# Causal attention in a kernel of eight layers: fp32 scores on 32-row tiles instead of bf16 scores on copied rows

## The chip, the cores and the metric

The kernel runs on one core of one Trainium2 chip. The metric is the time of one execution on that core in microseconds. TensorE (PE in the profile) multiplies matrices and writes to PSUM, VectorE (DVE) reduces and combines, ScalarE (ACT) copies and takes exponentials, GpSimd (POOL) fills and adds, and SyncE (SP) issues most transfers (DMA). The engines run by themselves and wait for one another by semaphores.

## The reference

The input is eight sequences of 512 tokens with 128 features. Each goes through eight residual layers: a linear attention with a feed-forward part, a mixture of low-rank experts, a causal attention, the mixture again, a memory layer, an adapted linear layer, an attention whose scores go through a small network, and the adapted linear layer again. The change is in the third. What it computes, with 16 heads of 8 features:

```
qkv = x @ qkv_w.T + qkv_b
q, k, v = ...                       # 16 heads x 512 tokens x 8 features
q = q * cos + rotate_half(q) * sin  # and k the same
scores = einsum('bhsd,bhtd->bhst', q, k) * (1 / sqrt(8))
scores = where(later token, lowest float, scores)
probs = softmax(scores, axis=-1)
out = einsum('bhst,bhtd->bhsd', probs, v) ...
out = out @ proj_w.T + proj_b
```

## The kernel before

All five engines run a loop over the eight sequences, each with its own list of work written out by hand, so the order on an engine is the order of the code. P is 128, T is 512 tokens, TT is the 4 blocks of 128 tokens. PS is PSUM with 8 banks of 512 fp32 columns. A matmul of the code in fp32 is two MATMUL records in the trace; a matmul in bf16 is one, and so is a transpose.

The causal attention of one sequence goes so:

- TensorE projects q, k, their rotated forms (L1204) and v (L1209, L1210). VectorE applies the rotary tables (L890, L891, L893); ScalarE copies v to SBUF (L566).
- The scores are to have fp32 accuracy but are computed in bf16. So VectorE splits q and k each into three bf16 parts (L895 to L900), and 24 transfers lay the six products of parts out as 48 contraction rows for each head: 14 by SyncE and 10 by GpSimd (`spread`, L323). The rows of two heads share the 128 partitions, and k is zero where the other head's rows are, so each matmul contracts over all 128 rows. GpSimd clears both buffers ahead of that (L434 and its neighbours).
- For each of the 4 query blocks ib and 16 heads the scores are computed twice. `scores` (L1219) makes queries x keys for the row maximum; a matmul with the identity adds the causal mask on the diagonal block (L1221), and VectorE reduces (L905). `scores_T` (L1236) makes keys x queries, with a mask matmul again (L1238), and ScalarE takes the exponential from PSUM (L590).
- The negative maxima of a query block are split into three bf16 parts (L912 to L918), transposed by TensorE (L1227), copied (L572) and put by two transfers into three more rows of q (L351), so that `scores_T` has them subtracted.
- The value product `times_v` (L1248) takes four heads at a time, each in its own 32 columns of the array. ScalarE copies the result (L578), TensorE transposes it (L1257), VectorE divides by the row sum (L925, L926).
- At the end the attention output is transposed (L1286), copied (L593) and multiplied with the output weights (L1291, L1292); VectorE adds the residual (L786).

`scores` runs 28 (MAX_AHEAD) ahead of `scores_T`, so maxima and exponentials of different heads are worked on at the same time. `scores` has three PSUM banks, `scores_T` two, the value product two.

Ahead of the loop the weights are loaded and tables are made (`setup` on VectorE).

## Time and profile before

| | us |
|---|---|
| three timed runs | 5023.82, 5024.61, 5030.14 (median 5024.61) |
| the profiled execution's own time | 5025.02 |
| its span | 5023.2 |
| PE busy | 3716.6 (74%) |
| DVE busy | 2361.2 (47%) |
| ACT busy | 1707.2 (34%) |
| POOL busy | 979.8 (20%) |

A share of busy time is a mean over stages that have different limits. PEclk is the clock that TensorE was granted, as a share of 2.4 GHz; it has two levels, 1.00 and 0.50 (2.4 and 1.2 GHz), and a number between them is a mean over time. Matmuls are pipelined: a record's duration holds the way through the array besides the time in which columns stream, so the rate is read from several records in a row.

One sequence takes about 624 us. The rows below are of the second sequence, whose causal attention stands at 773 to 862 us.

### The profile page before, as it was taken

What the parts mean: (1) busy time and instruction counts of PE and PEld (TensorE: products, weight loads), DVE (VectorE), ACT (ScalarE), POOL (GpSimd) and SP (SyncE); (2) the same over time, 40 slices, a digit from 0 to 9 for tenths busy, and PEclk for the clock granted to TensorE, in tenths of its full rate; (3) what the DMA queues carried; (4) which work ended last, traced back from release to release, by engine and by line L of the source; (5) the groups of instructions that cost most, each with busy time, mean ns of one, the idle gap of its engine ahead of it and who ended that gap; (6) DMA issues with size and microseconds to landing.
All of it is one profiled execution on the core that took longest, in us unless ns stands there. A gap on an engine that the chain in (4) does not pass through costs nothing.

```text
span 5023.2 us, 60096 instructions
## 1 busy us (share of the span) xinstructions
PE 3716.6 (74%) x21712; PEld 1988.8 (40%) x21712; DVE 2361.2 (47%) x6344; ACT 1707.2 (34%) x3857; POOL 979.8 (20%) x1385
## 2 busy tenths in 40 slices
PE   4778766787677876678767787677776687766877
PEld 2434344343443434433344334443344433334333
DVE  4464534645346443464434644346444454344553
ACT  1224412254122541225412344123541235312353
POOL 1032110321103211032110321104211041110411
PEclk8778877788777787778867889678886788867888
DMA  2101100011000210002100021000110001100011
GB/s 91 14 0 35 38 26 14 0 38 35 26 14 0 41 32 26 14 0 42 31 26 14 1 41 33 24 14 4 39 33 24 14 6 37 33 27 10 6 37 33
DMA packets 94049, 122.16 MB, mean 24 GB/s; under 512 B 22049, under 2 KB 86561, under 8 KB 92322
## 3 DMA queue, kind: packets, MB, share of 16 engines
q1 hardware_dynamic: 89890, 112.72, 10.3%
q0 software_dynamic: 3840, 5.27, 0.6%
q8 instruction: 190, 3.11, 0.3%
q14 instruction: 129, 1.06, 0.1%
HBM read 31.57 MB, written 2.10 MB: 7 GB/s over the span
## 4 chain that ended last, share of the span: by engine, by line
PE 46%; DVE 14%; issue 12%; SPq 11%; ACT 7%; DMA 6%; POOL 3%; POOLq 0%; DVEq 0%; ACTq 0%
SPq L363 10%; PE banks L1383 3%; PE banks L1448 3%; PE banks L1404 3%; PE banks L1195 3%; PE banks L1362 2%; PE banks L1363 2%; PE banks L1420 2%; DMA arena<-mixed_scores 2%; PE banks L1189 2%; DMA e_values<-arena 2%; DMA mixed_scores<-arena 2%; PE banks L1248 2%; PE banks L1236 1%; PE banks L1104 1%
## 5 line engine op out<-in xcount | busy, mean ns | idle before, releaser
L656 ACT ACTIVATE e_hidden<-e_hidden 128x448 f32<-128x448 f32 (+15 forms) x512 | 335.3, 658 | 643.5 <-DVE e_hidden L1008 643.3
L416 POOL TENSOR_TENSOR rstd<-var_plus_eps,constants 128x4 f32<-128x4 f32 x80 | 81.5, 1019 | 2094.6 <-DVE var_plus_eps L766 2094.6
L1008 DVE TENSOR_TENSOR e_hidden<-banks,e_hidden_table 128x448 f32<-128x448 f32 (+15 forms) x512 | 366.8, 721 | 150.1 <-PE banks L1404 148.7
L1420 PE MATMUL banks<-e_hidden,weights_e 128*64 128x32 f32 (+15 forms) x2048 | 397.3, 474 | 45.7 <-ACT e_hidden L656 45.7
L486 POOL TENSOR_TENSOR arena<-arena,weights_e 128x160 f32<-128x160 f32 (+7 forms) x256 | 199.1, 780 | 831.3 <-PE banks L1404 831.2
L1404 PE MATMUL banks<-arena,weights_e 32*64 32x192 f32 (+7 forms) x2048 | 228.3, 525 | 137.7 <-DMA arena<-mixed_scores 125.9
L1048 DVE TENSOR_TENSOR x<-banks,x 128x128 f32<-128x128 f32 x32 | 9.3, 292 | 605.6 <-PE banks L1455 605.6
L1104 PE MATMUL banks<-weights_a,x_normed 128*128 128x128 f32 x256 | 78.9, 460 | 285.7 <-DVE x_normed L770 285.7
L1219 PE MATMUL banks<-e_values,mixed_scores 128*128 128x512 bf16 (+3 forms) x512 | 159.1, 329 | 160.6 <-DMA e_values<-arena 152.5
L905 DVE TENSOR_REDUCE row_max<-banks 128x1 f32<-128x512 f32 (+3 forms) x512 | 215.1, 485 | 131.5 <-PE banks L1221 129.1
L529 ACT ACTIVATE x_normed_feature<-banks 128x256 f32<-128x256 f32 x144 | 53.1, 380 | 620.2 <-PE banks L1104 613.4
L590 ACT ACTIVATE arena<-banks 128x512 f32<-128x512 f32 (+3 forms) x512 | 213.4, 438 | 133.9 <-PE banks L1238 122.4
L486 POOL TENSOR_TENSOR mixed_scores<-mixed_scores,weights_e 128x32 f32<-128x32 f32 (+7 forms) x256 | 140.9, 553 | 568.9 <-PE banks L1404 568.9
L1420 PEld LDWEIGHTS banks<-e_hidden,weights_e 128*64 128x64 f32 x2048 | 116.8, 156 | 314.3 <-ACT e_hidden L656 180.1
L1383 PE MATMUL banks<-arena 64*128 64x384 f32 (+3 forms) x1024 | 221.0, 556 | 23.0 <-POOL arena L468 8.8
L1404 PE MATMUL banks<-mixed_scores,weights_e 32*64 32x64 f32 (+7 forms) x2048 | 176.2, 427 | 82.3 <-DMA mixed_scores<-arena 66.4
L1022 DVE CUSTOM_DVE_ANT_0 arena<-banks,arena 128x160 f32<-128x160 f32 (+7 forms) x256 | 130.1, 508 | 213.8 <-PE banks L1420 205.7
L1436 PE MATMUL banks<-weights_a,arena 128*128 128x128 f32 x768 | 158.0, 363 | 81.2 <-DVE arena L1037 48.8
L1448 PE MATMUL banks<-mixed_scores,e_values 128*64 128x128 f32 x1536 | 183.4, 401 | 6.6 <-ACT mixed_scores L666 6.6
L786 DVE TENSOR_TENSOR x<-banks,x 128x256 f32<-128x256 f32 x96 | 40.7, 424 | 312.3 <-PE banks L1196 162.0
L468 POOL TENSOR_TENSOR arena<-tmp 128x512 f32<-128x512 f32 x128 | 162.7, 1271 | 117.9 <-DVE tmp L998 117.9
L1022 DVE CUSTOM_DVE_ANT_0 mixed_scores<-banks,mixed_scores 128x32 f32<-128x32 f32 (+7 forms) x256 | 96.0, 375 | 173.9 <-PE banks L1420 161.6
(280 smaller groups left out, 7826.9 us busy)
## 6 DMA issues: line engine op xcount, KB each, us to landing
mixed_scores<-w_proj_dram SPq DMA_DIRECT2D x8, 2560.0 KB, 9.8
arena<-mixed_scores SPq DMA_DIRECT2D x32, 256.0 KB
arena<-mixed_scores SPq DMA_DIRECT2D x32, 240.0 KB
arena<-mixed_scores SPq DMA_DIRECT2D x32, 224.0 KB
arena<-mixed_scores SPq DMA_DIRECT2D x32, 208.0 KB
mixed_scores<-arena SPq DMA_DIRECT2D x32, 192.0 KB
mixed_scores<-arena SPq DMA_DIRECT2D x32, 176.0 KB
mixed_scores<-arena SPq DMA_DIRECT2D x80, 64.0 KB
```

Of the source, the lines that this page charges most:

```text
L363: sp.dma_start(mixed(ib, g, 0, n), raw_scores(ib)[QROWS * g:QROWS * (g + 1), :, 0:n]).then_inc(e_dma[g // 4], 16)
L468: nc.gpsimd.tensor_tensor(dst[:, n // 2, :], pair[:, 0, :], pair[:, 1, :], ALU.add).then_inc(e_add, 1)
L486: nc.gpsimd.tensor_tensor(f, f, e_bias_table[:, table_at(ib, g):table_at(ib, g) + w], ALU.add).then_inc(e_fk, 1)
L590: A(b_pT[:, n % 8, 0:w], PS[:, 4 + n % 2, 0:w], ACT.Exp, scale=B_SCALE).then_inc(b_exp, 1)
L656: A(hid, hid, ACT.Gelu).then_inc(e_gelu, 1)
L905: V_.tensor_reduce(mx[:, h:h + 1], PS[:, n % 3, 0:P * (ib + 1)], AX.X, ALU.max).then_inc(b_max, 1)
L1008: V_.tensor_tensor(e_hidden[:, n % 2, :, 0:w], PS[:, k:k + 2, 0:w], e_hidden_table[:, :, at:at + w], ALU.add).then_inc(e_hadd, 1)
L1022: V_.tensor_tensor_reduce(out=f, in0=PS[:, 6 + n % 2, 0:w], in1=f, scale=1.0, scalar=-3e38, op0=ALU.add, op1=ALU.max, accum_out=mx[:, g:g ...
L1383: mm(PS[:, score_bank(h), 0:w], QT[at:at + 64, h // 2, P * ib:P * (ib + 1)], KT[at:at + 64, h // 2, 0:w], start=True, stop=True).then_inc( ...
L1404: ins = mm(PS[at:at + 64, 2 + 2 * (n % 2) + r // 2, 0:width(ib, g)], W["e_mix_scores"][rows_, 64 * r:64 * (r + 1)], f[rows_, :], start=Tru ...
L1420: ins = mm(PS[at:at + 64, 6 + n % 2, 0:width(ib, g)], W["e_mix_back"][:, P * half + at:P * half + at + 64], e_hidden[:, n % 2, half, 0:wid ...
L1448: ins = mm(o, V[:, jb, 2 * c + a, :], probs_T(ib)[:, jb, :, 2 * c + a], start=jb == 0, stop=jb == ib)
```

## The change

The bf16 parts, their 24 transfers, the clearing of the two buffers and the eight transfers of the maxima go. The scores are computed in fp32 from q and k as they are. The features of the 16 heads are laid out so that the heads 4r to 4r+3 have the 32 partitions of quarter r; ScalarE makes four copies of q, the j-th with all but head 4r+j of each quarter set to zero (`b_qm`), so that a matmul over 32 rows gives the scores of one head. A step now takes the four heads of one j.

- The first half of the layer makes all maxima: 11 sets, each of four PSUM banks, one for each quarter. In the query blocks 0 and 1 a bank holds four or two heads. After the fp32 matmuls of a set a bf16 mask matmul follows for each bank, and VectorE reduces the bank in one instruction. PE and DVE alternate between the two halves of PSUM.
- The maxima are split and transposed once, for all blocks together.
- The second half goes by j and key block jb: 16 steps of 512, 384, 256 and 128 query columns, four times. In a step the four heads go as two pairs: two fp32 matmuls on 32 rows each, two bf16 matmuls on 32 rows that add the maxima (`maxima_pick`), two mask matmuls on 128 rows. Then comes the value product of the step before.
- Ahead of the loop the weights and tables of the layer are brought into the new order of features.

```diff
@@ names and buffers @@
...
+        maxima_pick = sb("b_maxima_pick_bf16", 4, BF16)
+        head_pick = sb("b_head_pick", 4)
+
+        def natural(v):
+
+            return v.rearrange("p (a d b) -> p b a d", a=2, d=B_HD)
...
-        b_q, b_k, b_rest = t(T), t(T), t(T)
-        b_parts = t(2 * 3, T // 2).bitcast(BF16)
...
+        b_q, b_k = t(T), t(T)
+        b_qm = t(4, T)
...
-        Q_PARTS, K_PARTS = (0, 0, 1, 0, 2, 1), (0, 1, 0, 2, 0, 1)
-        B_ROWS = len(Q_PARTS) * B_HD
-        SPREAD = [(which, part, prod) for which, parts in enumerate((Q_PARTS, K_PARTS))
-                  for part in range(3) for prod in range(6) if parts[prod] == part]
-        MAX_AHEAD = 28
-        POOL_SPREADS = 10
-        def spread(eng, a, which, part, prod):
-            at = 64 * a + B_HD * prod
-            dst = (b_qs, b_ks[:, 8 * a:8 * a + 8, :])[which]
-            return eng.dma_start(dst[at:at + B_HD, :, :], b_parts[64 * a:64 * a + 64, 3 * which + part, :])
+        SCORE_SETS = [(ib, j, n) for ib, n in enumerate((4, 2, 1, 1)) for j in range(0, 4, n)]
+        def head_rows(r):
+            return slice(QUARTER * r, QUARTER * (r + 1))
+        def step_of(q):
+            return q // TT, q % TT
...
@@ SyncE and GpSimd @@
-                if last >= 3:
-                    sp.wait_ge(b_ones, 1)
-                    for which, part, prod in SPREAD:
-                        sp.wait_ge(b_split, 3 * which + part + 1)
-                        spread(sp, 0, which, part, prod).then_inc(b_spread_even, 16)
-                    for which, part, prod in SPREAD[POOL_SPREADS:]:
-                        spread(sp, 1, which, part, prod).then_inc(b_spread_odd, 16)
-                    for ib in range(TT):
-                        sp.wait_ge(b_mTs, ib + 1)
-                        for a in range(2):
-                            at = 64 * a + B_ROWS
-                            sp.dma_start(b_qs[at:at + 3, :, P * ib:P * (ib + 1)],
-                                         b_maxT[24 * a:24 * a + 24, ib % 2, :]).then_inc(b_mrows[ib % 2], 16)
...
-                pool.wait_ge(x_shifted, 1)
-                settle(nc.gpsimd.memset(b_qs.rearrange("p b t -> p (b t)").bitcast(F32), 0.0))
-                settle(nc.gpsimd.memset(b_ks_flat, 0.0))
-                settle(nc.gpsimd.memset(b_ks_flat[32:64, 0:8 * T // 2], TWO_BF16_ONES))
-                nc.gpsimd.memset(b_ks_flat[96:128, 8 * T // 2:], TWO_BF16_ONES).then_inc(b_ones, 1)
-                pool.wait_ge(b_ones, 1)
...
+                    nc.gpsimd.memset(b_maxparts, 0.0).then_inc(b_ones, 1)
+                    nc.gpsimd.memset(b_val[:, :, :, B_HD + 1:], 0.0).then_inc(b_ones, 1)
                     nc.gpsimd.memset(b_val[:, :, :, B_HD:B_HD + 1], 1.0).then_inc(b_ones, 1)
-                    for which, part, prod in SPREAD[:POOL_SPREADS]:
-                        pool.wait_ge(b_split, 3 * which + part + 1)
-                        spread(pool, 1, which, part, prod).then_inc(b_spread_pool, 16)
...
@@ ScalarE @@
...
+                act.wait_ge(b_rope, 1)
+                for j in range(4):
+                    A(b_qm[:, j, :], b_q, ACT.Copy, scale=head_pick[:, j:j + 1]).then_inc(b_qmr, 1)
...
+                act.wait_ge(b_mT, 1)
+                A(b_maxT, PS[:, 3, :].bitcast(BF16)[:, 0:T], ACT.Copy).then_inc(b_mTs, 1)
+                for q in range(4 * TT):
+                    j, jb = step_of(q)
+                    w = T - P * jb
+                    for r in range(4):
+                        e = 4 * q + r
+                        act.wait_ge(b_st, e + 1)
+                        if q >= 2 and r == 0:
+                            act.wait_ge(b_pv, q - 1)
+                        A(b_pT[:, e % 8, 0:w], PS[:, e % 6, 0:w], ACT.Exp, scale=B_SCALE).then_inc(b_exp, 1)
...
@@ VectorE, once ahead of the loop @@
+            setup(V_.tensor_reduce(head_pick[:, :], ident.rearrange("p (r j d) -> p j r d", r=4, j=4), AX.XY, ALU.add))
+            by_head = ident.rearrange("p (r c) -> p r c", r=4)[:, :, 0:12].rearrange("p r (j s) -> p j r s", s=3)
+            setup(V_.tensor_reduce(small[:, 12:16], by_head, AX.XY, ALU.add))
+            setup(V_.tensor_copy(maxima_pick[:, :], small[:, 12:16]))
+            setup(V_.tensor_copy(tmp[:, 1, 0:P].rearrange("p (b a d) -> p b a d", b=8, a=2), natural(ident)))
+            dve.wait_ge(w_loaded["b"], 16)
+            four = weight_tiles["b"][:, 0:4 * D].rearrange("p (w c b) -> p w b c", w=4, c=16)
+            setup(V_.tensor_copy(tmp[:, 0, :].rearrange("p (w b c) -> p w b c", w=4, b=8), four))
+            setup(V_.tensor_copy(weight_tiles["b"][:, 0:4 * D], tmp[:, 0, :]))
+            dve.wait_ge(setup_pe, 5)
+            for dst, src in ((W["b_bias"], PS[:, 4, 0:4]), (W["b_cos"], PS[:, 5, :]), (W["b_sin"], PS[:, 6, :])):
+                setup(V_.tensor_copy(dst, src))
...
@@ VectorE, in the loop @@
-                    settle(V_.tensor_tensor(dst, tmp[:, 0, :], tmp[:, 1, :], ALU.add))
-                    V_.tensor_copy(b_parts[:, 3 * j, :], dst).then_inc(b_split, 1)
-                    dve.wait_ge(b_split, 3 * j + 1)
-                    settle(V_.tensor_tensor(b_rest, dst, b_parts[:, 3 * j, :], ALU.subtract))
-                    V_.tensor_copy(b_parts[:, 3 * j + 1, :], b_rest).then_inc(b_split, 1)
-                    dve.wait_ge(b_split, 3 * j + 2)
-                    V_.tensor_tensor(b_parts[:, 3 * j + 2, :], b_rest, b_parts[:, 3 * j + 1, :], ALU.subtract).then_inc(b_split, 1)
-                def row_max(n):
-                    ib, h = n // 16, n % 16
-                    dve.wait_ge(b_sc, n + 1)
-                    V_.tensor_reduce(mx[:, h:h + 1], PS[:, n % 3, 0:P * (ib + 1)], AX.X, ALU.max).then_inc(b_max, 1)
...
+                    V_.tensor_tensor(dst, tmp[:, 0, :], tmp[:, 1, :], ALU.add).then_inc(b_rope, 1)
+                    dve.wait_ge(b_rope, j + 1)
+                for t, (ib, j, n) in enumerate(SCORE_SETS):
+                    w = P * (ib + 1)
+                    for r in range(4):
+                        dve.wait_ge(b_sc, 4 * t + r + 1)
+                        V_.tensor_reduce(b_mx[:, ib, 4 * r + j:4 * r + j + n],
+                                         PS[:, 4 * (t % 2) + r, 0:n * w].rearrange("p (n w) -> p n w", n=n), AX.X, ALU.max).then_inc(b_max, 1)
+                dve.wait_ge(b_max, 4 * len(SCORE_SETS))
+                dve.wait_ge(b_ones, 3)
+                settle(V_.tensor_scalar(b_negmax, b_mx.rearrange("p b (r j) -> p (b r) j", r=4), -1.0, None, ALU.mult))
+                parts = b_maxparts_bf.rearrange("p (b c) -> p b c", c=QUARTER)[:, :, 0:12].rearrange("p b (j s) -> p b j s", s=3)
+                settle(V_.tensor_copy(parts[:, :, :, 0], b_negmax))
+                settle(V_.tensor_tensor(b_maxrest, b_negmax, parts[:, :, :, 0], ALU.subtract))
+                settle(V_.tensor_copy(parts[:, :, :, 1], b_maxrest))
+                V_.tensor_tensor(parts[:, :, :, 2], b_maxrest, parts[:, :, :, 1], ALU.subtract).then_inc(b_mparts, 1)
...
@@ TensorE @@
...
-                def scores(n):
-                    ib, h = n // 16, n % 16
-                    blk = h // 2
-                    if n >= 3:
-                        pe.wait_ge(b_max, n - 2)
-                    mm(PS[:, n % 3, 0:P * (ib + 1)], b_qs[:, blk, P * ib:P * (ib + 1)],
-                       b_ks[:, 8 * (h % 2) + blk, 0:P * (ib + 1)], start=True, stop=False)
-                    mm(PS[:, n % 3, P * ib:P * (ib + 1)], ident_bf, causal_mask, start=False, stop=True).then_inc(b_sc, 1)
...
-                def scores_T(n):
-                    ib, h = n // 16, n % 16
-                    blk = h // 2
-                    if n >= 2:
-                        pe.wait_ge(b_exp, n - 1)
-                    for jb in range(ib + 1):
-                        ins = mm(PS[:, 4 + n % 2, P * jb:P * (jb + 1)], b_ks[:, 8 * (h % 2) + blk, P * jb:P * (jb + 1)],
-                                 b_qs[:, blk, P * ib:P * (ib + 1)], start=True, stop=jb < ib)
-                    mm(PS[:, 4 + n % 2, P * ib:P * (ib + 1)], ident_bf, causal_mask_T, start=False, stop=True).then_inc(b_st, 1)
...
+                pe.wait_ge(b_qmr, 4)
+                pe.wait_ge(b_rope, 2)
+                pe.wait_ge(b_vs, 1)
+                for t, (ib, j, n) in enumerate(SCORE_SETS):
+                    w = P * (ib + 1)
+                    if t >= 2:
+                        pe.wait_ge(b_max, 4 * (t - 1))
+                    for k in range(n):
+                        for r in range(4):
+                            rows_ = head_rows(r)
+                            mm(PS[:, 4 * (t % 2) + r, w * k:w * (k + 1)], b_qm[rows_, j + k, P * ib:P * (ib + 1)], b_k[rows_, 0:w],
+                               start=k == 0, stop=False)
+                    for r in range(4):
+                        diag = PS[:, 4 * (t % 2) + r, 0:n * w].rearrange("p (n w) -> p n w", n=n)[:, :, P * ib:P * (ib + 1)]
+                        mm(diag, ident_bf, causal_mask.unsqueeze(1).to_broadcast([P, n, P]), start=False, stop=True).then_inc(b_sc, 1)
+                pe.wait_ge(b_mparts, 1)
+                for ib in range(TT):
+                    ins = nc.tensor.transpose(PS[:, 3, :].bitcast(BF16)[:, P * ib:P * (ib + 1)],
+                                              b_maxparts_bf[:, P * ib:P * (ib + 1)], ident_bf)
+                ins.then_inc(b_mT, 1)
+                def scores_T(q):
+                    j, jb = step_of(q)
+                    w = T - P * jb
+                    for pair in range(2):
+                        at = 4 * q + 2 * pair
+                        if at >= 6:
+                            pe.wait_ge(b_exp, at - 4)
+                        heads = (2 * pair, 2 * pair + 1)
+                        for r in heads:
+                            rows_ = head_rows(r)
+                            mm(PS[:, (4 * q + r) % 6, 0:w], b_k[rows_, P * jb:P * (jb + 1)], b_qm[rows_, j, P * jb:T],
+                               start=True, stop=False)
+                        for r in heads:
+                            rows_ = head_rows(r)
+                            mm(PS[:, (4 * q + r) % 6, 0:w], maxima_pick[rows_, j:j + 1].to_broadcast([QUARTER, P]), b_maxT[rows_, P * jb:T],
+                               start=False, stop=False)
+                        for r in heads:
+                            mm(PS[:, (4 * q + r) % 6, 0:P], ident_bf, causal_mask_T, start=False, stop=True).then_inc(b_st, 1)
+                def times_v(q):
+                    j, jb = step_of(q)
+                    pe.wait_ge(b_exp, 4 * q + 4)
+                    if jb == 0 and j >= 2:
+                        pe.wait_ge(b_od, j - 1)
+                    for r in range(4):
+                        ins = mm(PS[QUARTER * r:QUARTER * (r + 1), 6 + j % 2, P * jb:T], b_val[:, jb, 4 * r + j, :],
+                                 b_pT[:, (4 * q + r) % 8, 0:T - P * jb], start=jb == 0, stop=jb == TT - 1)
...
-                for n in range(MAX_AHEAD):
-                    scores(n)
-                    if n == 19:
-                        maxima_T(0)
-                for n in range(64):
-                    ib, h = n // 16, n % 16
-                    if h == 0:
-                        pe.wait_ge(b_mrows[ib % 2], 32 * (ib // 2 + 1))
-                    scores_T(n)
-                    if n % 4 == 1 and n > 4:
-                        times_v(n // 4 - 1)
-                    if n + MAX_AHEAD < 64:
-                        scores(n + MAX_AHEAD)
-                    if h == 6 and ib + 1 < TT:
-                        maxima_T(ib + 1)
-                    if h == 5 and ib:
-                        outputs_T(ib - 1)
+                for q in range(4 * TT):
+                    scores_T(q)
+                    if q:
+                        times_v(q - 1)
+                    if q % TT == 2 and q > TT:
+                        outputs_T(q // TT - 1)
```

On TensorE, the first half. Before, from the start of `scores`: one head of the query block at a time, score and mask in turn, all on 128 rows.

```order
L1219 MATMUL banks<-e_values,mixed_scores 128x128
L1221 MATMUL banks<-masks_and_identity_bf 128x128
L1219 MATMUL banks<-e_values,mixed_scores 128x128
L1221 MATMUL banks<-masks_and_identity_bf 128x128
L1219 MATMUL banks<-e_values,mixed_scores 128x128
```

Now, with all 11 sets in a row and nothing between them (arena is where `b_qm` and `b_k` lie):

```order
L1187 MATMUL banks<-arena 128x128 x16
L1191 MATMUL banks<-masks_and_identity_bf 128x512 x4
L1187 MATMUL banks<-arena 128x256 x8
L1191 MATMUL banks<-masks_and_identity_bf 128x2x128 x4
L1187 MATMUL banks<-arena 128x256 x8
L1191 MATMUL banks<-masks_and_identity_bf 128x2x128 x4
L1187 MATMUL banks<-arena 128x384 x4
L1191 MATMUL banks<-masks_and_identity_bf 128x128 x4
```

The transposed scores no longer stand between them; they begin after the last set.

On TensorE, the second half. Before, in the third query block, `scores` and `scores_T` of different heads in turn:

```order
L1219 MATMUL banks<-e_values,mixed_scores 128x512
L1221 MATMUL banks<-masks_and_identity_bf 128x128
L1236 MATMUL banks<-mixed_scores,e_values 128x128 x3
L1238 MATMUL banks<-masks_and_identity_bf 128x128
L1236 MATMUL banks<-mixed_scores,e_values 128x128 x3
L1238 MATMUL banks<-masks_and_identity_bf 128x128
L1248 MATMUL banks<-arena 32x128 x12
```

Now the step of key block 2 and, in its last row, the value product of key block 1:

```order
L1210 MATMUL banks<-arena 128x256 x2
L1214 MATMUL banks<-arena,b_maxima_pick_bf 128x256 x2
L1217 MATMUL banks<-masks_and_identity_bf 128x128 x2
L1210 MATMUL banks<-arena 128x256 x2
L1214 MATMUL banks<-arena,b_maxima_pick_bf 128x256 x2
L1217 MATMUL banks<-masks_and_identity_bf 128x128 x2
L1226 MATMUL banks<-arena 32x384 x4
```

Between two value products TensorE goes twice from matmuls on 32 rows to matmuls on 128 rows. Before, it stayed on 128 rows and 128 columns there.

## Rows read from the trace of the kernel before

**Rows 1.** Windows: busy us of each engine by stretch, granted clock, DMA share, GB/s

```profile
core 0: us, PE busy (x) PEld busy (x) DVE busy (x) ACT busy (x) POOL busy (x), PEclk, DMA share, GB/s
745.40:757.40 12.00, 8.22 (x12) 2.92 (x12) 5.04 (x13) 0.59 (x1) 1.84 (x2) 0.50 0.01 2
757.40:768.40 11.00, 10.95 (x40) 9.11 (x40) 0.91 (x3) 0.00 (x0) 0.00 (x0) 0.50 0.00 0
773.30:781.50 8.20, 8.15 (x24) 4.38 (x24) 4.64 (x8) 0.00 (x0) 2.49 (x6) 0.83 0.05 10
781.50:800.10 18.60, 0.00 (x0) 0.00 (x0) 3.95 (x7) 0.60 (x1) 3.75 (x7) 0.54 0.58 80
800.10:809.70 9.60, 7.83 (x58) 3.67 (x58) 8.67 (x33) 0.27 (x1) 0.00 (x0) 0.83 0.01 3
809.70:831.00 21.30, 20.81 (x274) 13.50 (x274) 20.41 (x48) 13.55 (x40) 0.00 (x0) 1.00 0.01 3
831.00:853.30 22.30, 18.27 (x357) 13.65 (x357) 2.44 (x10) 14.80 (x32) 0.00 (x0) 1.00 0.01 2
853.30:862.00 8.70, 6.20 (x24) 4.16 (x24) 1.89 (x6) 1.19 (x2) 0.00 (x0) 0.77 0.01 2
```

**Rows 2.** Timeline, projections to first scores: start us, us, engine, line, what, [idle before]

```profile
781.53 0.60 ACT L566 ACTIVATE arena<-banks 128x512 f32<-128x512 f32 x1 [8.24 <-PE banks L1210]
782.55 0.69 DVE L893 TENSOR_TENSOR arena<-tmp 128x512 f32<-128x512 f32 x1
800.13 0.29 PE L1219 MATMUL banks<-e_values,mixed_scores 128*128 128x128 bf16 x1 [18.63 <-DMA e_values<-arena]
```

**Rows 3.** Timeline of DVE, the maxima

```profile
812.57 7.61 DVE L905 TENSOR_REDUCE row_max<-banks 128x1 f32<-128x384 f32 x16
824.08 7.39 DVE L905 TENSOR_REDUCE row_max<-banks 128x1 f32<-128x512 f32 x12
831.50 0.17 DVE L912 TENSOR_SCALAR arena<-row_max 128x16 f32<-128x16 f32 x1
```

**Rows 4.** Timeline, transpose of the maxima and their copy

```profile
812.70 0.24 PE L1227 MATMUL banks<-masks_and_identity_bf,arena 128*48 128x128 bf16 x1
812.98 0.27 ACT L572 ACTIVATE arena<-banks 48x128 bf16<-48x128 bf16 x1 [0.25 <-PE banks L1227]
```

**Rows 5.** Timeline, the end of the transposed scores (rows*columns of the array after the operands)

```profile
847.50 0.40 PE L1236 MATMUL banks<-mixed_scores,e_values 128*128 128x128 bf16 x4
847.99 2.23 ACT L590 ACTIVATE arena<-banks 128x512 f32<-128x512 f32 x4 [0.80 <-PE banks L1238]
848.01 0.22 PE L1238 MATMUL banks<-masks_and_identity_bf 128*128 128x128 bf16 x1
849.51 1.08 PE L1248 MATMUL banks<-arena 128*32 128x128 f32 x32
```

**Rows 6.** Timeline of PE, changes between 128 rows and 32 or 1 rows

```profile
765.63 2.08 PE L1195 MATMUL banks<-weights_f,arena 128*128 128x128 f32 x8
767.63 0.79 PE L1196 MATMUL banks<-weights_f,arena 32*128 32x128 f32 x2
779.35 0.48 PE L1210 MATMUL banks<-rows 1*128 1x128 f32 x2
779.76 0.49 PE L1209 MATMUL banks<-weights_b,x_normed_feature 128*128 128x128 f32 x2
```

**Rows 7.** Timeline of PE, tiles of 32 and 64 rows, one alone and several at once

```profile
749.48 7.19 PE L1189 MATMUL banks<-arena,weights_f 32*128 32x512 f32 x8 [0.68 <-ACT arena L561]
1097.99 1.68 PE L1383 MATMUL banks<-arena 64*128 64x384 f32 x8 [0.29 <-ACT arena L644]
1199.62 1.77 PE L1404 MATMUL banks<-arena,weights_e 32*64 32x448 f32 x8 [4.38 <-DMA arena<-mixed_scores]
```

**Rows 8.** Timeline, ahead of the loop

```profile
27.34 2.87 DVE L730 TENSOR_TENSOR tmp<-weights_c,arena 128x512 f32<-128x512 f32 x4
36.09 0.23 DVE L746 CAST masks_and_identity_bf<-weights_a 128x128 bf16<-128x128 f32 x1
37.00 2.04 PE L1098 MATMUL banks<-weights_e 128*128 128x512 f32 x2 [1.67 <-DVE weights_e L749]
```

129 lines of the change are left out of this document (38 added, 91 removed).

## The prediction

> **What bounds the kernel now.** I read first the busy times by engine, then the windows of one sequence stage by stage, then the timeline inside the causal attention. TensorE is busy 74% of the span, so it is the engine to watch, but the share is a mean over stages. The windows of the second sequence [rows 1] show the layer in five pieces. From 773.3 to 781.5 us TensorE projects. From 781.5 to 800.1 it does nothing at all: VectorE splits q and k, and 24 transfers copy rows. The first score matmul at 800.13 had waited 18.63 us, for a transfer [rows 2]. From 800.1 to 809.7 VectorE is the busy one (8.67 of 9.6 us), from 809.7 to 831.0 TensorE and VectorE both (20.8 and 20.4 of 21.3), and from 831.0 to 853.3 TensorE (18.3 of 22.3) with ScalarE at 14.8. So the layer is a transfer wait of 18.6 us, then 53.2 us limited by TensorE and VectorE together, then a tail of 8.7 us.
>
> **How fast TensorE streams.** An fp32 record of 512 columns on one 32-row tile: eight in 7.19 us [rows 7], less some 0.37 us of way through the array, is 0.853 us each, with the clock at 0.50 [rows 1]. That is 0.213 us for 128 columns, and half of it, 0.107, at full clock. A matmul of the code is two such records. In bf16, four records of 128 columns take 0.40 us where one takes 0.22 [rows 5], so 0.056 us each at full clock, 0.107 at half.
>
> Tiles that use different rows run side by side. Eight records of 64 rows and 384 columns take 1.68 us [rows 7]; one after the other they would need 8 x 0.32 = 2.56. Eight records of 32 rows and 448 columns take 1.77 us there; one after the other at half clock they would need 6.0. So two or four tiles of 32 rows cost one.
>
> A change between 128 rows and fewer costs time. At half clock the eight records of L1195 would stream in 1.71 us, but the next group starts 2.00 us after [rows 6]: 0.29 us. At full clock two records of 128 columns stream in 0.21 us and the next group starts 0.41 us after [rows 6]: 0.20 us. About half of that is the fp32 weights coming in. For a change into bf16 or into the 32-column value product I take 0.10 and 0.15 us (full, half clock).
>
> **The change, part 1: the start.** The 24 transfers, the splitting and the clearing go. What the first score matmul waits for now: ScalarE copies v from 781.53 [rows 2], 0.5 us until the next can follow, then makes the four masked copies of q, 512 columns each. Four ScalarE instructions of 512 columns in a row take 2.23 us [rows 5]. That ends at 784.3. VectorE has k ready sooner: without its three-part split of q it ends near 781.0 what ended at 783.2 [rows 2]. So the scores start at 784.4 instead of 800.1. This is worth 15.7 us in each sequence.
>
> **Part 2: the first half (all maxima).** TensorE fills four banks while VectorE reduces the other four. VectorE: 12 reductions of 512 columns took 7.39 us, 0.616 each; 16 of 384 took 7.61, 0.476 each [rows 3]. Now there are 4 + 8 + 16 = 28 of 512 columns and 16 of 384: 17.2 + 7.6 = 24.9 us. TensorE needs for a set of 512 columns 2 x 0.853 + 0.29 + four masks of 128 (0.43) + 0.15 = 2.6 us at half clock and 1.4 at full, against 2.46 on VectorE. The first two sets are dense, so the clock should rise early, and VectorE sets the pace. To this comes the first set, which nothing hides: 8 records of 128 columns side by side (1.7), a change (0.15), a mask of 512 columns (0.43), the way through (0.2), 2.5 in all; and some 0.7 us of waits before the clock is up. Behind the last reduction five small VectorE instructions of 64 columns (I take 0.23 each; 0.17 at 16 columns [rows 3]), a transpose of four blocks (0.24 for one, then 0.06 each [rows 4]), a ScalarE copy of 512 columns (0.6) and the semaphores: 2.6. The first half is 24.9 + 3.2 + 2.6 = 30.7 us, to 815.1.
>
> **Part 3: the second half.** Before, this was partly beside the first: together they were 53.2 us. Now it comes after. For one j the steps have 512, 384, 256 and 128 columns, 1280 in all, that is 2.5 times 512. At half clock:
> - fp32 scores: two pairs x 2.5 x 2 records x 0.853 = 8.5 us. The mask matmul between two pairs uses all 128 rows, so the pairs can't overlap.
> - maxima in bf16: two pairs x 2.5 x 0.427 = 2.1
> - 16 masks x 0.107 = 1.7
> - value product, four heads side by side: 2.5 x 2 x 0.853 = 4.3
> - changes: five in a step. Eight into fp32 on 32 rows at 0.29, twelve others at 0.15: 4.1
>
> That is 20.8 us for a j, 83.2 for four. Three transposes of outputs between them cost 1.1 each (four records of 0.213 and a change), and the last exponentials and value product 1.1: **87.6 us at half clock**. At full clock the streaming is 8.35, the changes 8 x 0.20 + 12 x 0.10 = 2.8: 11.15 for a j, 44.6 for four, and with 2.4 of transposes and end **47 us**. ScalarE needs 0.56 us for an exponential of 512 columns [rows 5], under 23 us in all, so it is hidden in both cases, and so is VectorE.
>
> **Which clock.** This decides the result. The trace has stretches in which TensorE was busy and yet stayed at half clock. From 749.5 for 7.19 us it streamed without a gap, but on one tile of 32 rows [rows 7], at clock 0.50 [rows 1]. From 757.4 to 768.4 it was busy 10.95 of 11.0 us, with the matmuls of rows 6: 128 rows, changing to 32 rows and back, and the clock was 0.50 all the way [rows 1]. In contrast 773.3 to 781.5, dense fp32 on 128 rows, has 0.83: it rose there. And 831.0 to 853.3 kept 1.00 with 18.3 of 22.3 us busy: what was up stayed up. The second half starts after about 4.5 us in which TensorE does only four small transposes (last mask, reduction, splitting, copy). The clock fell after the projections, too: 0.54 in the mean over the idle 18.6 us [rows 1]. So it starts at half clock, and then it resembles the two stretches that stayed there: two tiles of 32 rows out of four, broken by changes. Only its value products of 512 and 384 columns use all rows for longer. I take it to stay at half clock, with a rise here and there: one of the eight sequences rising midway would save some 20 us in all.
>
> **The sum.** The scores of a sequence end at 784.4 + 30.7 + 87.6 = 902.7, before at 853.3: +49.4 us. The tail of 8.7 us had 0.77 of the clock [rows 1]; all at half it takes some 2 us more. (49.4 + 2) x 8 = 411, less 20. Ahead of the loop nine more VectorE instructions and three matmuls stand in the one chain: four instructions of 512 columns (2.87 us), five small ones at 0.23, two fp32 matmuls of 512 columns at 2.04, less what overlaps [rows 8]: 8 us. The sum is +399. The profiled execution was 5025.0 (span 5023.2), 0.4 over the median: **5425 us**, 8% slower.
>
> **Unknown costs, both ends.** No row has 32-row tiles with 128 output columns side by side. If they ran side by side as L1404 does, the price is as above; if pairs came one after the other, another 10.6 us for each j at half clock, 340 in all. I take the first, since both rows 7 say so and the 64-row ones have 128 columns. The changes into bf16 lie between 0 and 0.29 us: 12 x 4 x 8 of them, from -58 to +54 us around my 0.15. Feature order and head masks of q cost nothing in matmuls.
>
> **Rivals.**
> - *The clock rises part of the way* (0.28). For it: the value product of 512 columns with masks ahead of it, or one of 384 with a transpose of outputs behind it, is dense on all rows for 2 us or more. Once up, it has no long gap in which to fall. If each sequence rises about halfway, 20 us less in each, 31.4 x 8 + 8: 5284. Anything from 5130 to 5380 belongs here.
> - *Full clock throughout the second half* (0.12). For it: TensorE hardly idles there. 784.4 + 29.5 + 47 = 860.9, +7.6 a sequence, 61 + 8: 5094. Against it: the stretches at 749 and 757 us, as full as this one.
>   The Trainium skill ("TensorE: Matmul & The Clock Gate", "Why this matters for your kernels") asks only that TensorE be kept busy without long gaps to have the high clock. By that rule this rival would be the forecast. The trace disagrees for tiles on few rows: 10.95 of 11.0 us busy at 0.50.
> - *Not slower: the tiles of different shape overlap* (0.05). If TensorE let the next pair start on its rows while the mask and the other pair still stream, four heads would cost as two: (4.27 + 1.07 + 0.85) x 4 at full clock, about 25 us and then bound by ScalarE. 784.4 + 29.5 + 25 = 839, 14 us less in each, 114 - 8: 4919. It decides from the point where a change costs nothing. Against it: the 0.20 and 0.29 us [rows 6].
>   The Trainium skill ("TensorEngine Tiling (Array Packing)", "Key Properties") says that changing the tiling mode drains TensorE, which speaks against this rival as rows 6 do.
> - *Slower still* (0.05): pairs in series, or the first half bound by TensorE at half clock: 5480 and more.
>
> **How the numbers follow.** The forecast has 0.50, and its own range is 5380 to 5475. The range for 8 in 10 runs from the full clock's 5085 to 5470. This kernel's measurement tells about 0.2% (10 us) from no change. Faster has the 0.05 of the third rival; within 0.2% 0.02, if the full clock comes with cheaper changes; slower 0.93.
>
> **What would show it.** The first score matmul at 3 us after the v projection, not 18.6. Reductions without gaps in the first half, some 25 us of them. Then a stretch of 85 to 90 us with PEclk 0.50 in which ScalarE is busy under a third of the time and waits for the mask matmuls. POOL and SP idle there. The forecast is wrong if PEclk is near 1 in the second half, if the fp32 records of a pair do not start within hundredths of a microsecond of one another, or if the stretch from the last mask of a pair to the first record of the next is far from 0.3 us.

## The result and the profile after

The changed kernel takes 5266.6 us in the median of four runs (5239.93 to 5347.36), the kernel before 5027.4 us beside it (5023.82 to 5034.74). It is slower: 1.0455 times as long, with a 95% interval of 1.0416 to 1.0494. The ratio leaves out the highest of the four (mean granted clock 0.753), of which there is no trace; the median of the other three, 5254.3 us, is what the differences below are taken from. It is also the time of the profiled execution, whose span is 5252.5 and whose mean granted clock is 0.772.

The forecast of 5425 us was not met. What happened is the first rival, the clock that rises part of the way (5284).

The windows of the changed kernel show the second sequence stage by stage, and behind it the second half of the third and the fourth sequence. The columns are those of [rows 1]: stretch, length, busy time of each engine with its count of instructions, granted clock, DMA share, GB/s.

```profile
794.50:807.30 12.80, 9.67 (x28) 4.99 (x28) 4.21 (x6) 3.04 (x5) 0.77 (x2) 0.77 0.00 0
807.30:832.70 25.40, 19.18 (x172) 9.06 (x172) 22.60 (x42) 0.00 (x0) 0.00 (x0) 0.87 0.00 1
832.70:837.30 4.60, 0.69 (x6) 0.43 (x6) 3.00 (x9) 0.60 (x1) 0.00 (x0) 0.67 0.02 4
837.30:875.30 38.00, 38.00 (x164) 12.62 (x164) 0.00 (x0) 11.85 (x29) 0.00 (x0) 0.50 0.00 0
875.30:901.60 26.30, 26.30 (x234) 11.15 (x232) 1.65 (x6) 14.12 (x38) 0.00 (x0) 1.00 0.00 1
901.80:910.90 9.10, 6.61 (x28) 4.42 (x24) 1.84 (x6) 1.19 (x2) 0.00 (x0) 0.73 0.00 0
1483.00:1566.70 83.70, 83.70 (x392) 29.06 (x396) 1.64 (x6) 25.97 (x67) 0.00 (x0) 0.51 0.00 1
2152.90:2237.90 85.00, 85.00 (x396) 29.65 (x396) 1.65 (x6) 25.97 (x67) 0.00 (x0) 0.50 0.00 1
```

The reader is to see three things. The transfer wait of 18.6 us is gone, as [rows 2] let one expect. The first half keeps VectorE busy (22.60 of 25.4 us). And the second half is TensorE alone, busy without a pause, but in two clocks: 38.0 us at 0.50 and then 26.3 us at 1.00. The other sequences do the same 396 matmul records of the second half in this time (here and below it runs from the first score record to the start of the last records of the value product, 0.3 us before their end):

| sequence | second half, us | granted clock |
|---|---|---|
| 1, 2, 5, 6, 7, 8 | 64.3 to 64.4 | 0.70 |
| 3 | 83.7 | 0.51 |
| 4 | 85.0 | 0.50 |

The busy share hides this entirely. It is 100% of the stretch in all eight.

The timeline of TensorE around the rise in the second sequence (start, duration, engine, line, what):

```profile
871.01 0.39 PE L1217 MATMUL banks<-masks_and_identity_bf 128*128 128x128 bf16 x2
871.34 1.22 PE L1210 MATMUL banks<-arena 32*128 32x256 f32 x4
...
873.03 1.51 PE L1226 MATMUL banks<-arena 128*32 128x384 f32 x8
874.47 1.02 PE L1234 MATMUL banks<-weights_a,arena 128*128 128x128 f32 x4
875.42 0.49 PE L1210 MATMUL banks<-arena 32*128 32x128 f32 x4
```

Before the rise TensorE did the value product of 384 columns (L1226) and directly after it the transposes of outputs (L1234). The four scores records of 128 columns then take 0.49 us, where they take 0.80 at half clock (a row of the kernel with the outputs moved, below).

One more difference lies outside the causal attention, in the mixture ahead of it. In VectorE's timeline of the kernel before, and TensorE's wait for it:

```profile
740.38 3.22 DVE L870 TENSOR_SCALAR arena<-arena 128x4 f32<-128x4 f32 x1 [1.85 <-ACT arena L557]
744.05 3.34 DVE L875 TENSOR_SCALAR arena<-weights_f,arena 128x32 f32<-128x32 f32 x8
747.76 1.03 PE L1183 MATMUL banks<-weights_a,arena 128*32 128x128 f32 x4 [7.69 <-DVE arena L878]
```

The same three in the changed kernel:

```profile
766.45 0.17 DVE L848 TENSOR_SCALAR arena<-arena 128x4 f32<-128x4 f32 x1 [1.85 <-ACT arena L523]
767.06 1.75 DVE L853 TENSOR_SCALAR arena<-weights_f,arena 128x32 f32<-128x32 f32 x8
769.18 0.83 PE L1147 MATMUL banks<-weights_a,arena 128*32 128x128 f32 x4 [2.31 <-DVE arena L856]
```

An instruction on four columns took 3.22 us and now takes 0.17. From the mixture's first matmul of the experts to the projections of the causal attention it was 39.0 us in each sequence and is now 34.2 on average. What ran beside VectorE there was GpSimd's clearing, in the timeline of the kernel before:

```profile
738.20 1.80 POOL L433 MEMSET mixed_scores<- 128x2048 f32 x1
740.07 3.51 POOL L434 MEMSET e_values<- 128x4096 f32 x1
743.63 1.80 POOL L435 MEMSET e_values<- 32x2048 f32 x1
745.49 1.81 POOL L436 MEMSET e_values<- 32x2048 f32 x1
```

L870 was there to be read before: it ends at 743.60, in the very moment in which the long MEMSET ends.

### The profile page after: what moved, and what is told of

Its sections match the earlier page's. It is cut to its first block, busy times and chain, and to the rows that moved or that the text cites. A ratio compares the mean times of both kernels' runs of the same rounds, so it can differ in the third digit from the quotient of the medians.

```text
span 5252.5 us, 57535 instructions
## 1 busy us (share of the span) xinstructions
PE 4083.8 (78%) x20790; PEld 2025.0 (39%) x20790; DVE 2254.2 (43%) x6009; ACT 1706.9 (32%) x3865; POOL 864.8 (16%) x1281
## 3 DMA queue, kind: packets, MB, share of 16 engines
q8 instruction: 182, 2.98, 0.2%
## 4 chain that ended last, share of the span: by engine, by line
PE 49%; DVE 15%; issue 11%; SPq 10%; ACT 7%; DMA 4%; POOL 3%; POOLq 0%; DVEq 0%
SPq L337 10%; PE banks L1210 5%; DVE arena L878 3%; PE banks L1346 3%; PE banks L1411 3%; PE banks L1367 3%; PE banks L1159 2%; PE banks L1226 2%; PE banks L1325 2%; DMA arena<-mixed_scores 2%; PE banks L1326 2%; PE banks L1153 2%; PE banks L1383 2%; DMA mixed_scores<-arena 2%; PE banks L1217 1%
## 5 line engine op out<-in xcount | busy, mean ns | idle before, releaser
L554 ACT ACTIVATE arena<-banks 128x256 f32<-128x256 f32 (+3 forms) x512 | 196.0, 435 | 345.4 <-PE banks L1217 345.4
L1210 PE MATMUL banks<-arena 32*128 32x512 f32 (+3 forms) x1024 | 303.4, 681 | 5.5 <-ACT arena L545 5.5
L878 DVE TENSOR_REDUCE arena<-banks 128x1 f32<-128x512 f32 (+3 forms) x352 | 195.3, 633 | 56.2 <-PE banks L1191 55.4
```

The costliest lines, as they stand in the source:

```text
L554: A(b_pT[:, e % 8, 0:w], PS[:, e % 6, 0:w], ACT.Exp, scale=B_SCALE).then_inc(b_exp, 1)
L878: V_.tensor_reduce(b_mx[:, ib, 4 * r + j:4 * r + j + n], PS[:, 4 * (t % 2) + r, 0:n * w].rearrange("p (n w) -> p n w", n=n), AX.X, ALU.max ...
L1210: mm(PS[:, (4 * q + r) % 6, 0:w], b_k[rows_, P * jb:P * (jb + 1)], b_qm[rows_, j, P * jb:T], start=True, stop=False)
```

## The experiments

Theories. **Clock theory:** the second half costs 47 us at full clock and some 86 at half; everything between is the moment at which the clock rises, and it stays low because the half begins low. **Rival:** the 32-row tiles set the time, whatever the clock was ahead of them. Behind these stood the question what the pairing costs, and where the 39 us of the mixture come from. The diffs below are against the changed kernel, where nothing else is said, and show only the core of each edit. Where an edit adds lines, the second-half lines carry other numbers; the tables and sentences name them.

| run | edit | median us | ratio to before (95%) | second half, us |
|---|---|---|---|---|
| changed kernel | | 5266.6 (5254.3 without the highest) | 1.0455 (1.0416 to 1.0494) | 64.3 x6, 83.7, 85.0 |
| e1 | TensorE kept busy on 128 rows ahead of it | 5085.7 | 1.0122 (1.0104 to 1.0140) | 47.3 x8 |
| e2 | the same on 32 rows | 5418.6 | 1.0791 (1.0771 to 1.0811) | 75.0, 85.9 x7 |
| e3 | four heads together | 5002.3 | 0.9947 (0.9930 to 0.9964) | 36.5 x5, 38.9 x3 |
| e4 | e1 and e3 | 4987.7 | 0.9926 (0.9913 to 0.9940) | 35.2 x8 |
| e5 | e1 without the masks | 4951.6 | 0.9845 (0.9824 to 0.9866) | 30.8 x8 |
| e6 | transposes of outputs a step later | 5395.3 | 1.0736 (1.0714 to 1.0758) | 85.1 x7, 81.1 |
| e7 | the same a step earlier | 5238.3 | 1.0425 (1.0393 to 1.0456) | 62.1 to 62.5 x4, 71.9 to 72.3 x4 |
| e8 | e4, and q copied ahead of v | 4956.9 | 0.9855 (0.9837 to 0.9872) | 35.2 x8 |
| e9 | the clearing put back | 5403.1 | 1.0740 (1.0716 to 1.0763) | 74.1 x3, 85.0 x5 |
| e10 | e8 without added matmuls | 4981.1 | 0.9904 (0.9890 to 0.9918) | 38.3 to 40.1 |
| e11 | e1, the four masks together | 4978.7 | 0.9905 (0.9891 to 0.9919) | 35.3 x8 |
| e12 | kernel before, clearing later | 4985.7 | 0.9910 (0.9897 to 0.9923) | |

### e1: busy on all rows up to the second half

```diff
+                pe.wait_ge(b_max, 4 * (len(SCORE_SETS) - 1))
+                for _ in range(5):
+                    mm(PS[:, 7, :], ident, XT[:, :], start=True, stop=True)
                 pe.wait_ge(b_mparts, 1)
...
+                for _ in range(1):
+                    mm(PS[:, 7, :], ident, XT[:, :], start=True, stop=True)
                 pe.wait_ge(b_mTs, 1)
```

> Five fp32 matmuls of 512 columns on all 128 rows are added in the gap between the last mask matmul of the first half and the transposes of the maxima, and one more between these transposes and the second half. Their result is never used. Clock theory: what made the changed kernel 5267 and not 5094 us is that the second half begins at half clock, in all eight sequences (64.3 us where the clock rises at its middle, 84 where it does not, mean 69). With TensorE kept busy on all rows up to its first matmul the second half begins at full clock and takes 47 to 50 us: some 20 us less in each, 5267 - 160 = about 5105. The gap may become 1 us longer. Rival: the second half sets its own clock, the start doesn't matter (32-row tiles in pairs pull it down again at once, as before): 64 to 84 us as now, 5265 to 5290. A value between, near 5190, would mean that it falls again on the way.

Measured: 5085.67 us. The windows of its second sequence, the end of the gap and the second half:

```profile
816.60:823.10 6.50, 5.72 (x18) 2.48 (x18) 4.31 (x11) 0.60 (x1) 0.00 (x0) 1.00 0.01 3
823.10:870.40 47.30, 47.30 (x396) 19.43 (x396) 1.65 (x6) 25.96 (x67) 0.00 (x0) 1.00 0.00 1
```

Twelve matmul records in each sequence, whose result nobody reads, make the kernel 169 us faster (5254.3 to 5085.7). All eight second halves take 47.3 us at 1.00, the prediction's number for full clock (47). The mean over the eight falls from 69.4 to 47.3, which is 177 us; the first half and the gap behind it became 1.2 us longer in the mean (31.3 and not 30.1 us), which takes some 10 us of it back. The clock theory holds, and the rival falls: pairs on 32 rows keep the high clock once they have it.

### e2: the same matmuls on 32 rows

```diff
-                    mm(PS[:, 7, :], ident, XT[:, :], start=True, stop=True)
+                    mm(PS[:, 7, :], ident[0:32, :], XT[0:32, :], start=True, stop=True)
```

(against e1, in both places)

> The same six added matmuls in the same places, with the same number of columns, but with 32 rows each and not 128. TensorE is as long busy as with all rows. If what counts for the clock is how many rows work (the clock theory as I read it from the stretches of the kernel before that were busy on one 32-row tile at 0.50), nothing is gained: the second half begins at half clock, 64 to 85 us, 5265 to 5310 (at half clock the added matmuls may delay the transposes by 1 to 4 us in a sequence). Rival: any busy TensorE holds the clock: second half 47 to 50 us, about 5105.

Measured: 5418.55 us, slower than both theories said. The windows of its second sequence, gap and second half:

```profile
850.70:859.70 9.00, 8.68 (x16) 3.38 (x17) 3.84 (x10) 0.60 (x1) 0.00 (x0) 0.60 0.01 2
859.70:945.60 85.90, 85.90 (x398) 30.19 (x396) 1.65 (x6) 25.95 (x67) 0.00 (x0) 0.50 0.00 1
```

TensorE was busy 8.68 of 9.0 us in the gap, and the clock still fell (0.60 in the mean) and stayed at 0.50 for the 85.9 us behind it. So it isn't being busy that kept the clock up in e1, but being busy on all rows: the code of the two runs differs in nothing else. The Trainium skill ("TensorE: Matmul & The Clock Gate", "Why this matters for your kernels") asks for a busy TensorE without long gaps; for one 32-row tile at a time, and for the pairs behind it, e2 disagrees with that rule, and for 128 rows e1 agrees. What I missed: the rise midway was lost too, in seven sequences entirely, and the gap became some 3 us longer, since the added matmuls ran partly at half clock.

### e3 and e4: four heads together

```diff
-                    for pair in range(2):
-                        at = 4 * q + 2 * pair
-                        if at >= 6:
-                            pe.wait_ge(b_exp, at - 4)
...
+                    for r in range(4):
+                        rows_ = head_rows(r)
+                        if r % 2 == 0 and 4 * q + r >= 6:
+                            pe.wait_ge(b_exp, 4 * q + r - 4)
+                        mm(PS[:, (4 * q + r) % 6, 0:w], b_k[rows_, P * jb:P * (jb + 1)], b_qm[rows_, j, P * jb:T],
+                           start=True, stop=False)
+                    for r in range(4):
...
```

> In the second half the four heads of a step go together, four fp32 matmuls side by side on the four 32-row tiles, four maxima matmuls, four masks, not two pairs. Sum from the terms of the prediction: for one j two rounds of 2.5 x (2 x 0.853 + 0.427) become one, -5.3 us at half clock, and the changes go from 20 to 12, -1.7: 20.8 becomes 13.8 at half clock, and 11.1 becomes 7.6 at full. If the side-by-side price holds for four as for two and the clock stays as it is (rise in the middle): second half 69 x 0.67 = 46 us, 5267 - 8 x 23 = about 5080. If twice the rows also bring the clock up earlier: 32 to 36 us, about 4990. Rival (only two tiles run abreast, or ScalarE's exponentials with six banks become the pace: 16 a j at 0.33 to 0.56 us are 7 us, so never under 28 in all): second half over 60 us, 5200 or more.

> Both: four heads together in the second half, and the six added matmuls on all rows ahead of it. Clock theory and additive terms: second half at full clock 4 x 7.6 + 2.4 + 1 = 34 us against 69 now, 5267 - 8 x 35 = about 4985, under the kernel before (5027). Rival: with four heads together PE waits for exponentials at every step (only six banks, so the next four scores need the second exponential of the step before): 42 us or more, 5050 or more and slower than before.

Measured: 5002.34 us for e3 and 4987.71 for e4 (e3 with e1's added matmuls). Both beat the kernel before. The windows of e3, the second sequence up to the rise and as a whole, and the third:

```profile
811.40:815.30 3.90, 3.90 (x22) 1.52 (x24) 0.00 (x0) 1.21 (x3) 0.00 (x0) 0.50 0.00 0
811.40:847.90 36.50, 36.36 (x396) 15.40 (x396) 1.64 (x6) 24.13 (x67) 0.00 (x0) 0.95 0.01 1
1430.70:1469.60 38.90, 38.76 (x396) 16.12 (x396) 1.65 (x6) 24.13 (x67) 0.00 (x0) 0.88 0.01 1
```

Of the two branches of e3's expectation the second came: with four tiles at work the clock rises soon by itself (0.95 and 0.88 against 0.70). In five sequences it rises 3.3 to 4.0 us into the second half, ahead of its first value product, in three at 9.3 us. Four heads together at the old mean clock would have been 46 us by the terms of the expectation; it became 37.4 in the mean, and 69.4 before. At full clock the second half is 35.2 us in e4, against 34 from the terms of the prediction; against e1 the four heads save 12.1 us in each sequence. ScalarE is busy 24.1 us of it and does not set the pace.

### e5 and e11: what the masks cost

e5 leaves the second half's mask matmuls out, so what it computes isn't the causal attention; e11 only moves two of four in each step. Both against e1:

```diff
@@ e5 @@
-                               start=False, stop=False)
-                        for r in heads:
-                            mm(PS[:, (4 * q + r) % 6, 0:P], ident_bf, causal_mask_T, start=False, stop=True).then_inc(b_st, 1)
+                               start=False, stop=True).then_inc(b_st, 1)
@@ e11 @@
-                        for r in heads:
-                            mm(PS[:, (4 * q + r) % 6, 0:P], ident_bf, causal_mask_T, start=False, stop=True).then_inc(b_st, 1)
+                    for r in range(4):
+                        mm(PS[:, (4 * q + r) % 6, 0:P], ident_bf, causal_mask_T, start=False, stop=True).then_inc(b_st, 1)
```

> The kernel with the six added matmuls on all rows, and the 64 mask matmuls of the second half left out of each sequence (the causal mask is then missing from the exponentials; the row maxima keep it). The clock is held at full in both, so this prices the masks alone. Additive theory: 64 masks x 0.055 us = 3.5 us, and the changes fp32 - bf16 on 32 rows - bf16 on 128 rows - back become one fewer for each of 32 pairs (0.10): 3.2 us. Second half 47.3 - 6.7 = 40.6 us, 5086 - 54 = about 5032. Rival, from the prediction's case of overlap: the mask matmul on 128 rows is the only thing that keeps the two pairs apart, since they use different rows; without it the second pair starts while the first streams, a pair of pairs costs as one, and 4 x 2.67 = 10.7 us more go: second half near 30 us, 4950.

> The kernel with the added matmuls (clock at full, 47.3 us), with the same matmuls in the second half, still in pairs; only the two mask matmuls of the first pair move behind the second pair, so that all four masks stand together. Separation theory: a mask on all 128 rows between two pairs is what kept them from running side by side; now they do, and the second half comes close to the one with four heads together (35.2): 36 to 38 us, 5086 - 8 x 10 = about 5005. Rival: masks cost by themselves and by the changes: then only 16 changes into bf16 on 128 rows and 16 back go, 16 x 0.3 = 4.8 us: 42.5 us, 5047.

Measured: 4951.56 us for e5 and 4978.73 for e11, with second halves of 30.8 and 35.3 us against 47.3. The timelines of TensorE at the same step, at full clock. In e1:

```profile
834.09 1.13 PE L1213 MATMUL banks<-arena 32*128 32x512 f32 x4
835.05 0.38 PE L1217 MATMUL banks<-arena,b_maxima_pick_bf 32*128 32x512 bf16 x2
835.36 0.28 PE L1220 MATMUL banks<-masks_and_identity_bf 128*128 128x128 bf16 x2
835.58 1.13 PE L1213 MATMUL banks<-arena 32*128 32x512 f32 x4
836.54 0.38 PE L1217 MATMUL banks<-arena,b_maxima_pick_bf 32*128 32x512 bf16 x2
836.86 0.28 PE L1220 MATMUL banks<-masks_and_identity_bf 128*128 128x128 bf16 x2
837.07 0.43 PE L1229 MATMUL banks<-arena 128*32 128x128 f32 x8
```

And in e11:

```profile
817.13 1.15 PE L1213 MATMUL banks<-arena 32*128 32x512 f32 x8
818.10 0.40 PE L1217 MATMUL banks<-arena,b_maxima_pick_bf 32*128 32x512 bf16 x4
818.43 0.40 PE L1220 MATMUL banks<-masks_and_identity_bf 128*128 128x128 bf16 x4
818.76 0.42 PE L1229 MATMUL banks<-arena 128*32 128x128 f32 x8
```

Eight fp32 records take 1.15 us in e11 where four take 1.13 in e1; the four heads of a step take 1.63 us instead of 2.98. The matmuls are the same. So the price of the masks is mainly that a matmul on 128 rows between the pairs keeps them apart: of the 16.5 us that go without masks, 12.0 go by moving two of them. The remaining 4.5 us are left for the masks themselves and the change into and out of 128 rows once a step. In both runs the separation theory was right (30 and 36 to 38 us expected), and the rival that only summed changes wrong (40.6 and 42.5).

### e6 and e7: where the transposes of outputs stand

```diff
@@ e6 @@
-                    if q % TT == 2 and q > TT:
+                    if q % TT == 3 and q > TT:
@@ e7, with ScalarE's copy a step earlier too @@
+                    if q % TT == 1 and q > TT:
```

> The changed kernel, with one move: the four transposes of outputs stand behind the value product of 256 columns and no longer behind the one of 384, behind which the clock rose in six of eight sequences. Nothing is added or left out. Clock theory (the rise needs value product and transposes together as one dense stretch on all rows): that stretch gets 0.43 us shorter, the clock stays at half in all sequences, second half 86 us as with the added matmuls on 32 rows, 5400 to 5420. Rival: it rises at some point in the second half whatever stands there (for example at the 512-column value product, or simply after so many microseconds of work): six of eight at 64 us, 5265.

> The changed kernel, with the copy and the transposes of outputs moved one step the other way, behind the value product of 512 columns. The dense stretch on all rows gets 0.43 us longer (1.71 + 0.85 us at half clock). Clock theory: the rise comes one step earlier (6 us at half clock, worth 3 us) and in all eight sequences: 6 x 3 + 2 x 23 us less, about 5205. Rival: the place doesn't matter: 5265. If the transposes there wait for ScalarE, a gap of up to 1 us appears ahead of them in three places of each sequence, and nothing rises: 5400 and more.

Measured: 5395.29 us for e6, 5238.28 for e7. The windows of e6's second sequence and of the end of its seventh, its timeline at the spot where the changed kernel's clock rose, and that of the seventh sequence where its own rose:

```profile
859.00:944.10 85.10, 85.10 (x396) 29.53 (x396) 1.27 (x5) 25.95 (x67) 0.00 (x0) 0.50 0.00 1
4275.60:4281.00 5.40, 5.40 (x64) 2.76 (x60) 0.07 (x1) 2.21 (x8) 0.00 (x0) 1.00 0.01 3
```

```profile
894.74 1.51 PE L1226 MATMUL banks<-arena 128*32 128x384 f32 x8
896.18 0.80 PE L1210 MATMUL banks<-arena 32*128 32x128 f32 x4
...
898.50 1.08 PE L1226 MATMUL banks<-arena 128*32 128x256 f32 x8
899.51 1.12 PE L1234 MATMUL banks<-weights_a,arena 128*128 128x128 f32 x4
...
4273.72 1.94 PE L1226 MATMUL banks<-arena 128*32 128x512 f32 x8
4275.59 0.70 PE L1210 MATMUL banks<-arena 32*128 32x256 f32 x4
```

With not one instruction added or taken away, moving twelve transposes in each sequence made the kernel 141 us slower. The value product of 384 columns alone didn't bring the clock up, nor did that of 256 with the transposes behind it: seven sequences stay at half clock. So the six early rises of the changed kernel hang on the transposes directly behind that value product. They are not the only way up: the seventh sequence of e6 rises 75.7 us in, directly behind a value product of 512 columns with no transposes near it (81.1 us).

e7 is a half miss. In four sequences the rise came earlier, as expected: 33.1 us into the second half, against 38.0. In the other four it came only 55 us into it, so these take 72 us and are slower than in the changed kernel. Over all eight it is 5238 and not 5205, 16 us under the changed kernel, and the single times of the two overlap (5226 to 5256, 5240 to 5279).

### e8 and e10: the start

ScalarE copies q (four times) ahead of v, and TensorE waits for v only before the second set; both with four heads together. e8 has four and one added matmuls, e10 none.

```diff
+                act.wait_ge(b_rope, 1)
+                for j in range(4):
+                    A(b_qm[:, j, :], b_q, ACT.Copy, scale=head_pick[:, j:j + 1]).then_inc(b_qmr, 1)
                 act.wait_ge(b_proj, 3)
                 A(b_val[:, :, :, 0:B_HD], PS[:, 4, :].rearrange("p (t h d) -> p t h d", t=TT, h=B_HEADS),
                   ACT.Copy).then_inc(b_vs, 1)
...
+                    if t == 1:
+                        pe.wait_ge(b_vs, 1)
```

> Four heads together and the added matmuls (now four and one), and the start mended: ScalarE makes the four masked copies of q before it copies v (q is ready at 800.4 us in the second sequence, v at 804.2), and TensorE waits for v only before the second set. The first score matmul then comes right behind the projection of v: 3 us earlier in each sequence, and with no idle stretch between, so that the first set runs at full clock (0.8 us): 4988 - 8 x 3.8 = about 4957. Rival: the start is hidden, since VectorE's reductions set the pace behind it: no, they wait for the first set; if VectorE's work on k (till 803.3) and the copies end no earlier than now, 4988.

> Four heads together and the mended start, without any added matmul. With four heads the clock came up by itself near the start of the second half (36.5 to 38.9 us against 35.2 with the added matmuls), while these delay the transposes by 0.5 to 2 us. If the two only balance: within 8 us of the version with them, 4957. Clock theory in numbers: second half 1.3 to 3.7 us longer, transposes 0.5 us earlier: 4965 to 4980.

Measured: 4956.85 us for e8, the fastest kernel that computes everything: 1.45% under the kernel before. The window of the first half in its second sequence:

```profile
771.60:794.30 22.70, 16.45 (x175) 7.80 (x174) 20.96 (x39) 0.60 (x1) 0.00 (x0) 1.00 0.00 1
```

The scores start 9.0 us after the first projection instead of 12.7, and the first half runs at 1.00 instead of 0.87 and reaches its last mask in 22.6 us, not 23.8. e10 took 4981.10 us. Without the added matmuls its second half is 38.3 to 40.1 us (clock 0.85 to 0.90). That is 3.1 to 4.9 us longer, where 1.3 to 3.7 were expected, and the whole lies just above the 4965 to 4980; the expectation that the two balance is wrong. The added matmuls still pay when four heads run together: 24 us between the medians, 20 when each is taken against the kernel before beside it (5025.1 and 5029.1).

### e9 and e12: the clearing by GpSimd

```diff
@@ e9, the changed kernel with the clearing back @@
+                settle(nc.gpsimd.memset(flat_s, 0.0))
+                settle(nc.gpsimd.memset(flat_v, 0.0))
+                settle(nc.gpsimd.memset(flat_v[32:64, 0:2048], TWO_BF16_ONES))
+                settle(nc.gpsimd.memset(flat_v[96:128, 2048:], TWO_BF16_ONES))
                 if last >= 3:
@@ e12, the kernel before with the clearing later @@
-                pool.wait_ge(x_shifted, 1)
+                pool.wait_ge(f_gh, 4)
```

> The changed kernel, with the four clearing instructions of GpSimd put back where they stood in the kernel before, on the same memory (nothing reads it). In the kernel before one VectorE instruction of 4 columns of the mixture (L870) lasted 3.22 us beside the clearing and eight of 32 columns (L875) 3.34 us; in the changed kernel the same ones last 0.17 and 1.75 us, and TensorE's wait for them fell from 7.7 to 2.3 us. Theory: the clearing held up VectorE, and its removal is a gain of 4.6 to 5 us in each sequence that the prediction priced at nothing: 5267 + 8 x 4.8 = about 5305. Rival: these 5 us come from something else that differs in the mixture (the clock, transfers): 5267, and L870 stays at 0.17.

> The kernel before, with GpSimd's four clearing instructions made to wait for VectorE's last multiplication of the mixture: they then run from about 752 to 761 us of the second sequence, where VectorE is nearly idle (0.91 us of the 11 from 757.4). Theory (clearing holds up VectorE): the kernel before gets 4.6 us faster in each sequence: 5025 - 37 = 4988. Rival: 5025, or slower if the clearing then delays the first transfers.

Measured: 5403.07 us for e9 and 4985.73 for e12. VectorE's timeline in e9:

```profile
781.66 3.23 DVE L855 TENSOR_SCALAR arena<-arena 128x4 f32<-128x4 f32 x1 [1.85 <-ACT arena L530]
...
785.34 3.34 DVE L860 TENSOR_SCALAR arena<-weights_f,arena 128x32 f32<-128x32 f32 x8
```

And in e12:

```profile
736.23 0.17 DVE L870 TENSOR_SCALAR arena<-arena 128x4 f32<-128x4 f32 x1 [1.85 <-ACT arena L557]
...
736.84 1.75 DVE L875 TENSOR_SCALAR arena<-weights_f,arena 128x32 f32<-128x32 f32 x8
```

The two durations go with the clearing, there and back. e12 makes the kernel before 43 us faster by one changed wait. So the theory on the clearing holds in both directions.

e9's size was a miss: it took 149 us more (138 between the profiled executions), not 38. Its stretch in the mixture is 39.0 us again (39 us in all), as expected. The rest is the second half: not one line of it differs from the changed kernel, and it takes 74.1 us three times and 85.0 five times, 92 us more in all; 39 and 92 are nearly the 138. The windows of its second and third sequence:

```profile
856.70:930.80 74.10, 74.10 (x396) 26.44 (x396) 1.65 (x6) 25.97 (x67) 0.00 (x0) 0.59 0.00 1
1512.00:1597.00 85.00, 85.00 (x396) 29.62 (x396) 1.65 (x6) 25.98 (x67) 0.00 (x0) 0.50 0.00 1
```

A shift in time ahead of the layer thus decides where, and whether, the clock rises in it. That fits the changed kernel itself, where the same instructions rise in six sequences and not in two.

## Why the prediction was right and wrong

Right: the direction, what bounds each half and the price of the second half at each clock. The measured time lies in the range of 8 in 10 (5085 to 5470), but that range is wide because it holds both clocks, and the forecast's own range (5380 to 5475) missed it. Wrong: the choice of the likeliest case, at the step "I take it to stay at half clock, with a rise here and there: one of the eight sequences rising midway".

- **Start.** 15.7 us a sequence were to be gained; it was 14.1 in the second sequence and 14.9 in the mean. The scores start 12.7 us behind the first projection, not 11.1: the projections took 9.6 us at a clock of 0.71 and no longer 8.2 at 0.83. The first score matmul stands 3.1 us after the projection of v (3 expected). Costs 13 us over all.

```profile
794.50:804.10 9.60, 9.60 (x24) 4.93 (x24) 4.21 (x6) 0.00 (x0) 0.77 (x2) 0.71 0.00 0
807.25 1.02 PE L1187 MATMUL banks<-arena 32*128 32x128 f32 x12 [3.13 <-ACT arena L536]
```

- **First half.** 30.7 us expected, 30.1 measured as the mean (from the first score matmul to the first of the second half). VectorE's 44 reductions span 24.53 us (24.9 expected), in its timeline:

```profile
809.98 24.53 DVE L878 TENSOR_REDUCE arena<-banks 128x4 f32<-128x512 f32 x44 [6.75 <-PE banks L1191]
```

- **Second half, the price at each clock.** 87.6 at half clock: 85.0 and 85.1 us measured (fourth sequence, e6). 47 at full: 47.3 (e1). Pairs run side by side, the two pairs of a step one after the other: so it was (four fp32 records of 512 columns in 2.08 us at half clock, not 3.4; e1's rows above have 1.13 at full clock, where one after the other would need 1.7). The rival of overlapping shapes did not come; e11 showed how close it lay, since moving two masks let all four heads run at once.
- **Second half, the clock: the step that failed.** That "it resembles the two stretches that stayed there" [rows 1] held for most of it. The sentence behind it named the exception, value products of 512 and 384 columns on all rows, and even the transposes behind one of them stood under the first rival. In the forecast I gave that case one sequence in eight; it happened in six. To the end of their last records the eight second halves took 557 us, not 681: 124 us too much in the forecast, most of its error of 171. e6 shows that this spot makes the difference, e9 that the spot is not enough by itself. One of the two stretches was also read too simply: the one of 10.95 busy us is for the most part work on 128 rows (2.08 us, then 0.79 on 32 rows, in turn, [rows 6]), so it was a weak sign of what few rows do.
- **The clearing: a term left out.** "The clearing ... go" was counted at nothing, as GpSimd's work waits for nobody there. e9 and e12 showed that it slowed VectorE beside it: 39 us over eight sequences, which the change gained. The stretch in question stands in [rows 1] only from 745.4 on; I had not looked at VectorE ahead of it.
- **Tail and setup.** From the end of the last value product to the end of the layer it was 8.7 us before in the second sequence, and 10.7 were forecast for half clock. That was right where the clock was low: 10.6 in the fourth sequence and in seven of e6. In six sequences the clock was up when the tail began and it took 9.1, in the third 8.8: 12 us less over all than forecast. The setup costs 7.6 us, 8 expected.
- **The sequence that was read.** The forecast took the second sequence of the kernel before for all eight. Its causal attention lasts 88.2 us there, from the first projection to the last output matmul, and 89.1 in the mean: 8 us less to add over all.

From the forecast: 5425 + 13 - 5 - 124 - 39 - 12 - 8 = 5250 us, against 5254 in the profiled execution; the other 4 us lie in the other layers. The first rival's 5284 came near partly by luck: it counted a rise in all eight second halves (16 us too little) and the start 13 us too short, and against that left out the clearing, the shorter tail, the longer sequences before and some of the first half (64 us too much). The same sum can be put to the kernel whose clock stays low, e6: the forecast without its 20 us for a rise, 5445, then 12 us for the start, 1 less for the first halves, 21 less for the second halves, 2 less for the tail, 44 less for the mixture (33.6 us and not 39.0) and the same 8: 5381, and its profiled execution took 5389, with the other layers 8 us longer. So the error was not in the matmuls' prices.

What stays open: what exactly lets the clock rise at one passage and not at the next. In the changed kernel, e2 and e9 all eleven rises stand behind a value product of 384 columns with the transposes behind it. But that place comes three times in each second half, and it was passed 45 times in these runs with the clock staying low. e3 rises on four 32-row tiles before any value product, and e6 once behind a value product alone. The runs show that dense work on all rows just ahead, or four tiles at once, goes with a rise, and that the moment matters; they do not show a rule.

## What to carry to other kernels

Price a stage at both granted clocks, and if they differ by as much as here (47 and 86 us), treat the clock at its start as part of the design: e1 moved the whole kernel by 169 us with matmuls whose results nobody reads. When small tiles run side by side, look for the one instruction on all rows between them, and put all such instructions of a step together (107 us by moving two masks). Before an engine's work beside the critical path is priced at nothing, read the other engines' durations beside it: a four-column instruction of 3.22 us was the sign.

## What the runs showed of the hardware

- TensorE busy 8.68 of 9.0 us, most of it on one 32-row tile, let the granted clock fall from 1.00 to 0.50; with the same number of matmuls on 128 rows it stayed at 1.00 (e2, e1).
- Work that ran at 0.50 for 85 us ran at 1.00 for 47 us when it began at 1.00. Pairs of 32-row tiles, mixed with masks on all rows, hold either level.
- At full clock eight fp32 records of 512 columns on four 32-row tiles take 1.15 us, four on two tiles 1.13 (e11, e1). With two masks on all 128 rows between the pairs, four heads of a step take 2.98 us and not 1.63.
- GpSimd's MEMSET beside VectorE: an instruction of 0.17 us took 3.22, until the MEMSET ended; eight of 32 columns took 3.34 us and not 1.75. Other VectorE instructions beside the same MEMSETs kept their length (the tensor-tensor one of four columns at 743.85 us, L872, took 0.16 us, as it does in the changed kernel).
